# Second layer's attention: two batches in different columns of TensorE, and rows of context loaded from another queue

## The edit

Batches 2g and 2g + 1 are one group. The scores of the first go to partitions 0 to 55 of a bank, those of the second to 64 to 119, and so do the weighed rows; the maximum, the exponentials, the turning of the weights and the normalisation are each one instruction for both (120 partitions, 8 of them between the two unused). The turned weights take four banks' worth of tiles instead of two. `cT` and `cr` have four buffers each; `cT` is released by the scores alone. `cr` is loaded from GpSimd's queue, in three transfers of 500 rows, with four neighbouring rows to a partition (4 KB runs instead of 2 KB). The first layer's load of the same chunks gets the same order of rows.

```diff
-CBUF = 3
+CBUF = 4
+SIDE = 64
+BOTH = SIDE + S
+GROUPS = B // 2
...
         def load_chunk(sp, n):
-            sp.dma_start(ctx_in[n % 2].rearrange("p (j r) d -> p j r d", r=2),
-                         ctx_rows[n * CH:(n + 1) * CH, :].rearrange("(j p r) d -> p j r d", p=KT, r=2)).then_inc(ctx_loaded[n % 2], 16)
+            sp.dma_start(ctx_in[n % 2],
+                         ctx_rows[n * CH:(n + 1) * CH, :].rearrange("(p j) d -> p j d", p=KT)).then_inc(ctx_loaded[n % 2], 16)
...
-                def load_batch(b):
+                def load_turned(b):
                     if b >= CBUF:
-                        sp.wait_ge(av_ready, b - CBUF + 1)
+                        sp.wait_ge(s_ready, 4 * (b // 2 - CBUF // 2 + 1))
                     sp.dma_start(cT[b % CBUF], ctxT_dram.rearrange("c p k -> p c k")[:, :, b * KEYS:(b + 1) * KEYS]) \
-                        .then_inc(ctx_loaded[b % CBUF], 16)
-                    sp.dma_start(cr[b % CBUF].rearrange("p (j r) d -> p j r d", r=2), ctx[b].rearrange("(j p r) d -> p j r d", p=KT, r=2)) \
-                        .then_inc(ctx_loaded[b % CBUF], 16)
+                        .then_inc(turned_loaded[b % CBUF], 16)
...
+            @block.gpsimd
+            def _(pool):
+                def load_rows(b):
+
+                    if b == CBUF - 1:
+                        pool.wait_ge(turned4, 6)
+                    if b >= CBUF:
+                        pool.wait_ge(av_ready, b // 2 - CBUF // 2 + 1)
+                    for a in range(3):
+                        pool.dma_start(cr[b % CBUF][a], ctx[b][a * CH:(a + 1) * CH, :].rearrange("(p j) d -> p j d", p=KT)) \
+                            .then_inc(rows_loaded[b % CBUF], 16)
+
+                pool.wait_ge(att_loaded, 16 * HEADS)
+                for b in range(B):
+                    load_rows(b)
...
+                def weigh_values(g):
+                    pe.wait_ge(pT_copied, 4 * (g + 1))
+                    for b in (2 * g, 2 * g + 1):
+                        pe.wait_ge(rows_loaded[b % CBUF], 48 * (b // CBUF + 1))
+                    if g >= 1:
+                        pe.wait_ge(o1T_copied, 2 * g)
                     for k in range(NK1):
                         w = KT if k < NK1 - 1 else S
...
+                        for side in range(2):
+                            b = 2 * g + side
+                            values = cr[b % CBUF][k // KPC][:, k % KPC, :] if k < NK1 - 1 else v1[:, b, :]
+                            m = pe.matmul(banks[6][side * SIDE:side * SIDE + S, 0:D], p1T[0:w, k, side * SIDE:side * SIDE + S], values,
+                                          start=(k == 0), stop=(k == NK1 - 1))
                     m.then_inc(av_ready, 1)
...
                         for h in range(2):
-                            if i < 3:
-                                m = pe.matmul(banks[i][0:S, 0:CH], q1T[:, h, b * S:(b + 1) * S], cT[b % CBUF][:, h, i * CH:(i + 1) * CH],
-                                              start=(h == 0), stop=(h == 1))
...
+                            for side in range(2):
+                                b = 2 * g + side
+                                scores = banks[i][side * SIDE:side * SIDE + S, :]
+                                if i < 3:
+                                    m = pe.matmul(scores[:, 0:CH], q1T[:, h, b * S:(b + 1) * S], cT[b % CBUF][:, h, i * CH:(i + 1) * CH],
+                                                  start=(h == 0), stop=(h == 1))
```

More of the change, by code:

```diff
@@ L975, in to_fp8 @@
                 return nc.vector.tensor_tensor(out_ap, out_ap, power, ALU.add)
-            kTf = tensor(c, "kTf", [128, 2, D], F32)
-            k_r16 = tensor(c, "k_r16", [128, 2, D], I16)
-            k_rb = tensor(c, "k_rb", [128, 2, D], BF16)
+            p1_all = tensor(c, "p1", [128, 2, KEYS + S], F32)
+            kTf = p1_all[:, 0, 0:2 * D].rearrange("p (c d) -> p c d", d=D)
+            k_r16, k_rb = (p1_all[:, 1, i * D:(i + 1) * D].bitcast(t).rearrange("p (c d) -> p c d", d=D) for i, t in enumerate((I16, BF16)))
             k_int = tensor(c, "k_int", [128, 2, D], BF16)
@@ L989, in build @@
             tg = tensor(c, "tg", [RT, 4], F32)
-            y = tensor(c, "y", [RT, NRT, D], F32)
+            y_all = tensor(c, "y", [128, NRT, D], F32)
+            y = y_all[0:RT, :, :]
             x1, x2 = (w_in[0:RT, :, i, :] for i in range(2))
             x3 = att
-            xc = tensor(c, "xc4", [RT, NRT, D], F32)
-            xs = tensor(c, "xs4", [RT, NRT, D], F32)
+            xc_all = tensor(c, "xc4", [128, NRT, D], F32)
+            xs_all = tensor(c, "xs4", [128, NRT, D], F32)
+            xc, xs = xc_all[0:RT, :, :], xs_all[0:RT, :, :]
             st = tensor(c, "st4", [RT, 4, 8, NRT], F32)
@@ L1005, in build @@
             v1 = tensor(c, "v1", [S, B, D], F32)
+            NK1 = KEYS // KT + 1
             per = KEYS // KT * D * 2
-            cr = [v_int[0:KT, i * per:(i + 1) * per].bitcast(F32).rearrange("p (k d) -> p k d", d=D) for i in range(2)]
+            cr = [[v_int[0:KT, i * per + a * KPC * D * 2:i * per + (a + 1) * KPC * D * 2].bitcast(F32).rearrange("p (k d) -> p k d", d=D)
+                   for a in range(3)] for i in range(2)]
             cT = [v_int[:, 2 * per + i * 4 * KEYS:2 * per + (i + 1) * 4 * KEYS].bitcast(F32).rearrange("p (c k) -> p c k", c=2)
                   for i in range(2)]
[L1011 to L1017, removed]
+            q_words = q_stat[0:KT, :, :].rearrange("p a b -> p (a b)").bitcast(F32)
+            cr.append([q_words[:, a * KPC * D:(a + 1) * KPC * D].rearrange("p (k d) -> p k d", d=D) for a in range(3)])
+            cr.append([t[0:KT, :, :] for t in (xc_all, xs_all, y_all)])
+            cT += [keys[0][:, i * 4 * KEYS:(i + 1) * 4 * KEYS].bitcast(F32).rearrange("p (c k) -> p c k", c=2) for i in range(2)]
+            p1 = p1_all[0:BOTH, :, :]
+            p1T = tensor(c, "p1T", [KT, NK1, BOTH], F32)
+            bst = tensor(c, "bst", [BOTH, GROUPS, 8], F32)
+            o1 = tensor(c, "o1", [BOTH, D], F32)
+            PT_BANKS = (4, 5, 7, 4)
+            PT_TILES = [range(4 * i, min(4 * i + 4, NK1)) for i in range(4)]
             names = ("kT_ready4", "k_rb_ready", "k_back_ready", "kb_ready", "sf_ready", "wT_ready", "wT_copied", "gates_ready")
@@ L1025, in build @@
              av_ready, o1_ready, o1T_ready, o1T_copied, steps4, h_ready, gate_used, up_used, gelu_ready, act_rdy, out_ready, out_stored) = (sem(c, n) for n in names)
-            ctx_loaded = [sem(c, f"ctx4_loaded{i}") for i in range(CBUF)]
+            turned_loaded = [sem(c, f"turned_loaded{i}") for i in range(CBUF)]
+            rows_loaded = [sem(c, f"rows_loaded{i}") for i in range(CBUF)]
             gate, hact, power, *pairs = (keys[0][:, 4 * KEYS + i * 2 * ROWS:4 * KEYS + (i + 1) * 2 * ROWS]
@@ L1056, in _ @@
                 for b in range(B):
-                    load_batch(b)
+                    load_turned(b)
                 sp.wait_ge(out_ready, 1)
@@ L1094, in _ @@
                     divide_by_sums(dve, PAIRS - 1, part)
+                step(nc.vector.memset(banks[1][32:64, ROWS:512], 0.0))
                 dve.wait_ge(kT_ready, 1)
@@ L1155, in _ @@
                     nc.vector.tensor_copy(k1T[:, h, :], banks[4 + h][:, 0:ROWS]).then_inc(k_copied, 1)
[L1157 to L1163, removed]
-                            .then_inc(pT_copied, 1)
-                    nc.vector.tensor_copy(p1T[0:S, NK1 - 1, :], banks[5][0:S, 6 * S:7 * S]).then_inc(pT_copied, 1)
@@ L1167, in normalise @@
[L1167 to L1177, removed]
@@ L1179, in _, with turned_weights @@
-                for b in range(B):
-                    z = bst[:, b, :]
+                def turned_weights(g):
+                    if g >= 1:
+                        dve.wait_ge(av_ready, g)
+                    for i, tiles in enumerate(PT_TILES):
+                        w = KT if i < 3 else S
+                        dve.wait_ge(pT_ready, 4 * g + i + 1)
+                        nc.vector.tensor_copy(p1T[0:w, tiles[0]:tiles[-1] + 1, :],
+                                              banks[PT_BANKS[i]][0:w, 0:len(tiles) * BOTH].rearrange("p (a s) -> p a s", s=BOTH)) \
+                            .then_inc(pT_copied, 1)
@@ new lines, in normalise, with output_turned @@
+                def normalise(g):
+                    dve.wait_ge(av_ready, g + 1)
+                    if g >= 1:
+                        dve.wait_ge(o1T_ready, g)
+                    nc.vector.tensor_scalar(o1[:, :], banks[6][0:BOTH, 0:D], bst[:, g, 7:8], None, ALU.mult).then_inc(o1_ready, 1)
+                def output_turned(g):
+                    dve.wait_ge(o1T_ready, g + 1)
+                    for h in range(2):
+                        nc.vector.tensor_copy(aT[:, h, 2 * g * S:2 * (g + 1) * S].rearrange("p (b s) -> p b s", s=S),
+                                              banks[6][:, D + h * 2 * SIDE:D + (h + 1) * 2 * SIDE].rearrange("p (b s) -> p b s", s=SIDE)[:, :, 0:S]) \
```

(92 more changed lines are left out.)

## The computation

```python
q = jnp.einsum('bsd,ed->bse', x, wq)
k_new = jnp.einsum('bsd,ed->bse', x, wk)
v_new = jnp.einsum('bsd,ed->bse', x, wv)
k = jnp.concatenate([k_cache, k_new], axis=1)      # k_cache = v_cache = ctx
v = jnp.concatenate([v_cache, v_new], axis=1)
scores = jnp.einsum('bqd,bkd->bqk', q, k) * scale
attn = jax.nn.softmax(scores, axis=-1)
out = jnp.einsum('bqk,bkd->bqd', attn, v)
return jnp.einsum('bqd,ed->bqe', out, wo)
```

## Baseline

| | |
|---|---|
| time, median of 3 runs | 1383.52 us (1382.57 to 1385.57) |
| the profiled execution's own time | 1382.67 us |
| its span in the trace | 1380.9 us |
| TensorE busy over the span | 1207.6 us (87%) |
| VectorE / ScalarE / GpSimd busy | 1141.0 / 951.6 / 883.5 us |
| moved by SyncE's and ScalarE's transfers (one queue) | 165.10 MB, 55.4% of 16 engines' span |

### One profiled run, no edit

The page is one execution under the profiler, slowest core; times in us unless marked ns, Lnnn a source line. Parts: engine busy times, 40 slices in busy tenths (PEclk is TensorE's granted clock), DMA queues, the critical chain, the costliest instruction groups (busy, mean ns, idle before and its releaser), DMA issues. The chain is left out here.

```text
span 1380.9 us, 30940 instructions
## 1 busy us (share of the span) xinstructions
PE 1207.6 (87%) x10027; PEld 718.6 (52%) x10027; DVE 1141.0 (83%) x2019; ACT 951.6 (69%) x1558; POOL 883.5 (64%) x774
## 2 busy tenths in 40 slices
PE   3999999449999999999999999999999963978863
PEld 2888888303555555555555555555555542433432
DVE  4588888899999999999999999999999937322246
ACT  1344444248999999999999999999999961101113
POOL 2154455555999999999998999998888870000000
PEclk8999999758999999999999999999999986889986
DMA  2456655575776767777778767767776556155200
GB/s 86 145 189 201 206 197 172 139 199 100 140 122 123 145 129 136 141 125 137 144 121 139 146 118 142 145 118 143 144 115 111 109 97 192 73 159 179 109 0 14
DMA packets 424449, 184.65 MB, mean 134 GB/s; under 512 B 375859, under 2 KB 405579, under 8 KB 424360
## 3 DMA queue, kind: packets, MB, share of 16 engines
q1 hardware_dynamic: 404776, 165.10, 55.4%
q10 hardware_dynamic: 19584, 18.44, 4.1%
HBM read 63.04 MB, written 32.35 MB: 69 GB/s over the span
## 5 line engine op out<-in xcount | busy, mean ns | idle before, releaser
L911 DVE TENSOR_REDUCE mx<-m_ps 128x500 f32 (+1 forms) x1344 | 802.0, 711 | 4.2 <-PE m_ps L815 4.0
L891 ACT ACTIVATE probs<-x_ps,nbias,sq_tile 128x1000 uint8<-128x1000 f32 x672 | 785.9, 1197 | 23.9 <-PE x_ps L823 14.6
L795 POOL CAST probsT<-words 125x1024 bf16<-125x1024 uint8 x672 | 675.0, 1043 | 89.6 <-PE o_ps L835 49.1
L815 PE MATMUL m_ps<-keys,q_stat 128*128 128x500 bf16 x1344 | 490.1, 382 | 30.9 <-PEq L640 23.3
L823 PE MATMUL x_ps<-keys,q_stat 128*128 128x500 bf16 x1344 | 399.1, 378 | 16.9 <-ACT probs L891 10.4
L835 PEld LDWEIGHTS o_ps<-v_int,probsT 125*128 125x128 bf16 x5376 | 294.6, 96 | 197.9 <-POOL probsT L795 5.3
L835 PE MATMUL o_ps<-v_int,probsT 125*128 125x32 bf16 x5376 | 321.2, 177 | 4.6 <-POOL probsT L795 4.6
L815 PEld LDWEIGHTS m_ps<-keys,q_stat 128*128 (+1 forms) x1344 | 130.1, 97 | 180.3 <-DVE mx L911 92.0
L418 PE MATMUL kv_ps<-wkv,v_int 128*125 128x256 f32 x768 | 182.1, 381 | 0.0
L418 PEld LDWEIGHTS kv_ps<-wkv,v_int 128*125 128x125 f32 x768 | 135.7, 189 | 23.3 <-issue 0.2
L891 ACT ACTIVATION_READ_ACCUMULATOR probs<-x_ps,nbias,sq_tile (+1 forms) x672 | 143.1, 213 | 0.0
(11 more groups left out here) (208 smaller groups left out, 845.5 us busy)
## 6 DMA issues: line engine op xcount, KB each, us to landing
kT_split<-v_int ACTq DMA_DIRECT2D x72, 250.0 KB, 3.3
keys<-kT_split SPq DMA_DIRECT2D x240, 75.0 KB, 2.7
v_int<-in_ctx SPq DMA_DIRECT2D x24, 500.0 KB
ctxT<-v_int SPq DMA_DIRECT2D x24, 500.0 KB, 4.5
v_int<-ctxT SPq DMA_DIRECT2D x6, 1500.0 KB
v_int<-in_ctx SPq DMA_DIRECT2D x6, 1500.0 KB
words<-probs SPq DMA_TRANSPOSE x336, 3.3
keys<-ctxT SPq DMA_DIRECT2D x2, 1500.0 KB
```

Of the source, the lines that this page charges most:

```text
L795: m = nc.gpsimd.tensor_copy(probsT[0:KT, u % RING, r, :, :], pairs[:, :, :, r])
L815: pe.matmul(m_ps[:, k % MB, 0:CH], q_flat[:, bass.ds(n * 128, 128)], keys[pair % 2][:, k * CH:(k + 1) * CH], start=True, stop=True).then_i ...
L891: nc.scalar.activation(probs[:, at:at + len(ks) * CH // BLK, 0:BLK].rearrange("p (a b) c -> p a b c", a=len(ks)), x_ps[:, k % XB:k % XB + ...
L911: nc.vector.tensor_reduce(mx[:, bass.ds(in_pair(n, pair), 1), k], m_ps[:, k % MB, 0:CH], AX_X, ALU.max).then_inc(max_ready, 1)
```

## A guess before measuring

The prediction took TensorE's products and its waits for context to fill the second layer's 140.4 us stretch; 40 us from overlap plus 16 us of waits, 56 us off, gave 1328 us, range 1310 to 1362.

## Measured

New time over old: 0.9434, so faster.

The changed kernel took 1304.57 us (median; 1302.87 to 1309.71) against 1383.25 us for the kernel before on the same chip: a ratio of 0.9434, 95% interval 0.9421 to 0.9446, 78.7 us less. The forecast was 1328 us with a range down to 1310 us; the direction was right and the forecast gain too small. The profiled execution took 1309.71 us with a span of 1308.0 us. It is the slowest of the four measured; the others lie between 1302.87 and 1304.84 us. So the traces explain 72.9 us of span, and almost 6 us of the median's gain are in no trace.

The account below looks back on a forecast made before the run.

Parts of the forecast that it names:

- TensorE bounds the stretch: Second layer, first score product to output projection, 140.4 us: TensorE's work, about 13 us a batch, plus 21.1 us waiting for context.
- the two columns overlap: Second layer's attention: products of two batches in different columns expected to overlap; if not, 1383.5 - 22 = 1361 us.
- The overlap term: Second layer's attention: a pair costs about 14 us instead of 26; four pairs save about 45 us, less some 5 us.
- The waits: TensorE's waits for context in the stretch: 16 of 21.1 us go, 5 stay for rows whose buffers come free late.
- The sum: Second layer's stretch: 40 + 16 = 56 us off, all on the path.
- The strongest way to slower: Row loads: GpSimd's queue at half the 120 GB/s, 25 us a batch, stretch ending near 1351 us: 1408 us; slower 0.03.
- Behind it nothing changes: After the second layer's output projection: no change in time.
- the first layer's load gives nothing: First layer's changed load: gives nothing, as TensorE is busy throughout there.

## Looking back

### Why the prediction's direction was right and its size wrong

The main cause of the 78.7 us: two batches' products run at the same time in different columns, which halves what bounded the second layer's attention, and rows from GpSimd's queue arrive fast enough that TensorE does not wait instead. The stretch from the attention's first scores to its output projection went from 140.4 to 65.2 us. With both products of a pair in the same columns, all else kept, the kernel took 1350.4 us instead of 1304.6, and the same 48 weighing instructions 10.53 us instead of 5.35. With the columns but the old loading it took 1357.6 us, with the new loading but one batch at a time 1357.2 us. Neither part carries the gain: columns alone took 27.4 us off the stretch, loading alone 26.8 us, both 75.2 us. The columns without the loading only turn TensorE's work into waits for context, 46 us where there were 21.

The forecast was that 56 us go: 40 by the overlap and 16 of waiting. The mechanism was right; the terms were too small. Point by point:

- **TensorE bounds the stretch, and the two columns overlap: right.** The prediction had no row for it and said so. 24 score instructions now take 5.25 us where 12 took 5.21. TensorE: Matmul & The Clock Gate of the Trainium skill, Part 3 (Packing small matmuls), says that small products in distinct column groups run concurrently. The trace agrees: 10.53 / 5.35 is a factor of 1.97 for two.
- **The overlap term, 40 us: the step that failed most; it measured 50 us.** The prediction put a pair at 14 instead of 26 us, called that about 45 us for four pairs (four times 12 is 48), and took 5 us off for two passes in order and wider turns. A pair took 25.8 us before (1205.75 to 1218.63 is 12.88 us a batch) and takes 13.27 us. Neither of the costs taken off shows. Each pass of one batch starts within 0.1 us of a pass of its partner. With both products in the same columns a pair took 24.09 us, so the overlap by itself is worth some 43 us. Thirteen turns 120 wide take 1.80 us where a batch's 56 wide took 1.56, so two batches share them, and the wider turns gave most of the other 7 us.
- **The waits, 16 of 21.1 us gone: too small; 19.4 us went.** The prediction kept 5 us for rows whose buffers come free late, and gave the new queue no rate of its own. Such rows do come late, but land at 244 GB/s instead of 120, and one wait of 1.7 us is left. With the rows on ScalarE's queue, at 131 GB/s, weighing waited 19.6 us for them. DMA: Bandwidth & Descriptors of the Trainium skill (Why a DMA increments its semaphore by 16 and not by 1) says that a transfer is spread over the largest number of engines up to 16 that divides the slowest dimension of both its sides, and that on trn2 GpSimd's queue gives some copies all 16. By that rule 125 partitions would mean 5 of 16 engines, a share of 0.31 as an estimate. The traces fit: a share of 0.32 to 0.35 from SyncE's and ScalarE's queues, 1.00 from GpSimd's. The turned context, 128 partitions wide, showed 0.78 at 272 GB/s on SyncE's queue before. Which engines were busy no run shows, and rows with another number of partitions were not tried.
- **Slower products behind a wait: put at nothing; some 5.3 us.** Before, three waits of 4.1 to 9.2 us left TensorE at the lower of its two levels, 1.2 GHz: behind a wait of 9.15 us the first 3.3 us of scores were granted 0.55, and eight score instructions took 5.03 us instead of 3.56. These three groups of scores and the last weighing (7.07 instead of 5.35 us) cost 7.0 us. In the changed kernel only the last weighing runs so, about 1.7 us. The length of the wait alone does not decide: behind 1.27 and 1.30 us scores took the full-speed 3.56 us, and the last weighing of the kernel before ran slowly behind 1.00 us. What else decides no run here separates.

Rows of the kernel before for these points, and two stretches of it, behind the long wait and a few microseconds later (granted clock, DMA share and GB/s are the last three columns):

```profile
1191.98 7.07 PE L1362 MATMUL bank<-wT,nT 128*56 128x256 f32 x32
...
1205.75 5.35 PE L1387 MATMUL bank<-v_int,p1T 125*56 125x256 f32 x24
...
1218.63 5.35 PE L1387 MATMUL bank<-v_int,p1T 125*56 125x256 f32 x24
...
1233.69 5.03 PE L1405 MATMUL bank<-v_int,q1T 128*56 128x500 f32 x8 [9.15 <-DMA v_int<-in_ctx]
...
1249.37 3.56 PE L1405 MATMUL bank<-v_int,q1T 128*56 128x500 f32 x8 [1.27 <-DMA v_int<-in_ctx]
...
1318.22 7.07 PE L1387 MATMUL bank<-v_int,p1T 125*56 125x256 f32 x24 [1.00 <-DVE p1T L1165]
...
1233.70:1237.00 3.30, 3.30 (x5) 1.02 (x6) 0.00 (x0) 0.00 (x0) 0.00 (x0) 0.55 0.34 130
1240.30:1244.00 3.70, 3.70 (x18) 1.85 (x18) 2.31 (x8) 0.63 (x2) 0.00 (x0) 1.00 0.33 124
```

- **The sum.** 50.1 + 19.4 + 5.3 is 74.8 us; the stretch lost 75.2 us. What was forecast as 56 us was a sum with both main terms cut for caution and one term missing. The missing term could be seen ahead: eight batches of 13 us and 21.1 us of waits are 125 of the 140.4 us. Of the other 15 us, 7.0 were the slow products, and 7.1 the products that make the new values, once for all batches, which did not change.
- **The strongest way to slower, GpSimd's queue at half the old rate: not seen.** It delivers twice the old rate. With rows in 2 KB runs it gives 199 GB/s where 4 KB runs give 249, and the kernel loses about 7 us.
- **"Behind it nothing changes", "the first layer's load gives nothing": not contradicted.** From the output projection to the end are 54 us in both traces. The first layer is 2 to 3 us longer in the profiled execution, with no sign that the order of rows did it: with the 2 KB order put back the kernel was within 1 us of it there.
- **Open:** 78.7 us of median against 72.9 us of traced span. The profiled execution was some 5 us above the other three, and no trace of a quicker one exists. Nor was it measured alone what the fourth buffer gives, or the earlier release of the turned context.

### What to carry to other kernels

When one engine's work and the loads behind it are nearly level, price a change to one by what the other then bounds, and look for a change of both: here each part gave 27 us and both gave 75. For a load, read its share of the DMA engines beside its GB/s: 0.33 at 130 GB/s says that the engines stand idle two thirds of the time, and here another queue brought 244 GB/s at 1.00. A share of 1.00 is not yet a ceiling: in the same 10 us GpSimd's queue moved 199 GB/s with 2 KB runs and 249 with 4 KB, both at a share of 1.02. And look at the products behind a long wait: behind waits of 4.1 to 9.2 us they ran at the lower clock level at first, here 1.5 to 2.2 us each time.

### What the runs showed of the hardware that was not expected

- The same 500 KB transfers of 125 partitions in 4 KB runs moved 131 GB/s at a share of 0.32 from ScalarE's queue and 244 GB/s at 1.00 from GpSimd's.
- ScalarE issuing nine such transfers in a row stood still: two issues took 19.52 us and three more 7.74 us, and 29.1 us went by before its next copy. On GpSimd's queue six issues took 3.35 us.
- Two-pass single-precision products overlap fully in two column halves: 24 score instructions take 5.25 us where 12 took 5.21, and a pass of each side starts at the same time (both at 1221.66 us).
- With the DMA engines busy throughout (share 1.02) 2 KB runs moved 199 GB/s and 4 KB runs 249 GB/s, both from GpSimd's queue.
